# The last expert FFN in spans of four tiles, and its turned rows made inside the join before it

## What was changed

In the join, the row statistics are finished group by group of five tiles, the rows are normalised, turned on TensorE eight tiles behind the products and copied to the buffer of turned rows, and VectorE sums each group; the choice of experts starts from the five sums. The separate block for this goes. The weights of the chosen experts are loaded as soon as the choice is known, each expert's first weights under a semaphore of its own, ahead of the second ones. In the FFN one first product takes four tiles (500 columns, the last span one tile), with two buffers of hidden values for four tiles each, and the second products of four tiles follow each other. The loops on TensorE and ScalarE are written out, and the dummy products ahead of the FFN are 12 and 10 where there were 22 and 12. The diff, cut to its core:

```diff
-def stage_join(c, s, tag, normed, raw, factors, bias, acc):
+def stage_join(c, s, tag, normed, raw, factors, bias, acc, mean, rstd, rows_t):
...
+    RING, GROUPS, KC = 3, T // U, D // 128
+    STATS, NORMAL, TURN, SUM = 2, U + 2, U + 3, 2 * U + 4
+    LAST = T + 2 * U
...
+    ps_t = [c.banks[b][:, 0:KC * P] for b in (2, 3, 4)]
+    rows = raw[:, RING:RING + U, :]
...
+        def norm_stats(g):
+            here = slice(g * U, (g + 1) * U)
+            dve.wait_ge(stats_done, (g + 1) * U)
+            link(V.tensor_tensor(dm[:, :], st[:, here, 1], st[:, here, 4], ALU.subtract))
+            link(V.tensor_tensor(mean[:, here], st[:, here, 1], st[:, here, 4], ALU.add))
+            link(V.tensor_scalar(mean[:, here], mean[:, here], 0.5, None, ALU.mult))
+            link(V.tensor_tensor(dm[:, :], dm[:, :], dm[:, :], ALU.mult))
+            link(V.tensor_tensor(var[:, :], st[:, here, 2], st[:, here, 5], ALU.add))
+            link(V.scalar_tensor_tensor(out=var[:, :], in0=dm[:, :], scalar=D / 4.0, in1=var[:, :], op0=ALU.mult, op1=ALU.add))
+            V.tensor_scalar(var[:, :], var[:, :], 1.0 / D, LN_EPS, ALU.mult, ALU.add).then_inc(var_ready, 1)
+            dve.wait_ge(std_ready, g + 1)
+            link(V.reciprocal(rstd[:, here], std[:, :]))
+
+        def normalise(t):
+            if t >= U:
+                dve.wait_ge(turned, t - U + 1)
+            V.tensor_scalar(rows[:, t % U, :], acc[:, t, :], mean[:, t:t + 1], rstd[:, t:t + 1],
+                            ALU.subtract, ALU.mult).then_inc(normal, 1)
+
+        def sum_up(g):
+            dve.wait_ge(kept, (g + 1) * U)
+            V.tensor_reduce(sums[:, :, g], rows_t[:, :, g * U * P:(g + 1) * U * P], AX.X, ALU.add).then_inc(summed, 1)
+
+        for t in range(LAST + 1):
+            if t < T:
+                dve.wait_ge(multiplied, t + 1)
+                if t >= RING:
+                    dve.wait_ge(added, t - RING + 1)
+                V.tensor_tensor(raw[:, t % RING, :], ps[t % RING], bias, ALU.add).then_inc(biased, 1)
+            if 0 < t <= T:
+                add(t - 1)
+            if STATS <= t < T + STATS:
+                take_stats(t - STATS)
+            g, k = divmod(t - NORMAL, U)
+            if 0 <= g < GROUPS:
+                if k == 0:
+                    for j in range(U):
+                        if j == 0:
+                            norm_stats(g)
+                        if j < 2 or t >= T:
+                            normalise(g * U + j)
+                elif t - k < T and k <= 3:
+                    normalise(g * U + k + 1)
+            g, k = divmod(t - SUM, U)
+            if k == 0 and 0 <= g < GROUPS:
+                sum_up(g)
+
+    @stage.scalar
+    def _(act):
+        def root(g):
+            act.wait_ge(var_ready, g + 1)
+            nc.scalar.activation(std[:, :], var[:, :], ACT.Sqrt).then_inc(std_ready, 1)
+
+        root(0)
         for t in range(T):
-            dve.wait_ge(multiplied, t + 1)
-            if t >= RING:
-                dve.wait_ge(added, t - RING + 1)
-            V.tensor_tensor(raw[:, t % RING, :], ps[t % RING], bias, ALU.add).then_inc(biased, 1)
-            if t:
-                add(t - 1)
-            if t > 1:
-                take_stats(t - 2)
-        add(T - 1)
-        take_stats(T - 2)
-        take_stats(T - 1)
+            g, k = divmod(t, U)
+            if k == 3 and g + 1 < GROUPS:
+                root(g + 1)
+            act.wait_ge(turned, t + 1)
+            nc.scalar.copy(rows_t[:, :, t * P:(t + 1) * P],
+                           ps_t[t % RING].rearrange("p (j r) -> p j r", j=KC)).then_inc(kept, 1)
 
     @stage.tensor
     def _(pe):
-        for t in range(T):
-            pe.wait_ge(*normed.bank_done(min(len(BANKS_OF) - 1, t // BANK_TILES + (1 if t >= 2 else 0))))
+        def turn(t):
+            if t == 0:
+                pe.wait_ge(*normed.bank_done(len(BANKS_OF) - 1))
+            pe.wait_ge(normal, t + 1)
             if t >= RING:
-                pe.wait_ge(biased, t - RING + 1)
-            for n, (left, right) in enumerate(factors):
-                mm = nc.tensor.matmul(ps[t % RING], left[:, t * P:(t + 1) * P], right, start=(n == 0), stop=(n == len(factors) - 1))
-            mm.then_inc(multiplied, 1)
+                pe.wait_ge(kept, t - RING + 1)
+            for j in range(KC):
+                last = nc.tensor.transpose(ps_t[t % RING][:, j * P:(j + 1) * P], rows[:, t % U, j * 128:(j + 1) * 128],
+                                           c.ident[0:P, 0:P])
+            last.then_inc(turned, 1)
+
+        for t in range(T + TURN):
+            if t < T:
+                pe.wait_ge(*normed.bank_done(min(len(BANKS_OF) - 1, t // BANK_TILES + (1 if t >= 2 else 0))))
+                if t >= RING:
+                    pe.wait_ge(biased, t - RING + 1)
+                for n, (left, right) in enumerate(factors):
+                    mm = nc.tensor.matmul(ps[t % RING], left[:, t * P:(t + 1) * P], right, start=(n == 0),
+                                          stop=(n == len(factors) - 1))
+                mm.then_inc(multiplied, 1)
+            if t >= TURN:
+                turn(t - TURN)
 
...
-def stage_pick_experts(c, s, tag, rows_ready, rows_t, router, bias, picked, picked_w):
+def stage_pick_experts(c, s, tag, sums, summed, router, bias, picked, picked_w, loads):
...
+    @stage.sync
+    def _(sp):
+        sp.wait_ge(picked_made, 1)
+        loads.start(sp, picked)
...
-        dve.wait_ge(*rows_ready)
-        link(V.tensor_reduce(mean[:, :], rows_t[:, :, :], AX.X, ALU.add))
+        dve.wait_ge(*summed)
+        link(V.tensor_reduce(mean[:, :], sums[:, :, :], AX.X, ALU.add))
...
-        link(V.tensor_copy(picked[:, :], top_i[0:1, 0:TOPK]))
+        V.tensor_copy(picked[:, :], top_i[0:1, 0:TOPK]).then_inc(picked_made, 1)
...
+class PickedWeights:
...
+        self.w1, self.b1 = sb("w1", [128, TOPK, D // 128, H1]), sb("b1", [128, TOPK, H1 // 128])
...
+    def start(self, sp, picked):
+        w1, w2, b1, b2 = self.given
+        FC = H1 // 128
+        experts = [sp.value_load(picked[0:1, k:k + 1], min_val=0, max_val=EXPERTS - 1) for k in range(TOPK)]
+        for k, e in enumerate(experts):
+            sp.dma_start(self.w1[:, k, :, :], w1[ds(e, 1)].rearrange("a p j h -> (a p) j h")).then_inc(self.w1_in[k], 16)
+            sp.dma_start(self.b1[:, k, :], b1[ds(e, 1)].rearrange("a p j -> (a p) j")).then_inc(self.w1_in[k], 16)
+        for k, e in enumerate(experts):
+            sp.dma_start(self.w2[:, k * FC:(k + 1) * FC, :], w2[ds(e, 1)].rearrange("a p j h -> (a p) j h")).then_inc(self.w2_in, 16)
+            sp.dma_start(self.b2[:, k, :], b2[ds(e, 1), :].broadcast_to([P, D])).then_inc(self.b2_in, 16)
...
-    RING = (0, 1, 2, 0, 1)
-    BACK = (2, 2, 5, 3, 3)
+    WIDE, RING = 4, 3
+    spans = [(a, min(a + WIDE, T)) for a in range(0, T, WIDE)]
...
-    hidden = [sb(f"hidden{k}", [128, F, P]) for k in range(U)]
+    w1_sb, w2_sb, b1_sb, b2_sb = loads.w1, loads.w2, loads.b1, loads.b2
...
-    ps_h = [c.banks[b][:, 0:P] for b in range(4)]
+    ps_h = [c.banks[b][:, 0:WIDE * P] for b in range(4)]
...
-        for k in range(TOPK):
-            e = sp.value_load(picked[0:1, k:k + 1], min_val=0, max_val=EXPERTS - 1)
-            sp.dma_start(w1_sb[:, k, :, :], w1[ds(e, 1)].rearrange("a p j h -> (a p) j h")).then_inc(w1_in, 16)
-            sp.dma_start(b1_sb[:, k, :], b1[ds(e, 1)].rearrange("a p j -> (a p) j")).then_inc(w1_in, 16)
-            sp.dma_start(w2_sb[:, k * FC:(k + 1) * FC, :],
-                         w2[ds(e, 1)].rearrange("a p j h -> (a p) j h")).then_inc(w2_in, 16)
-            sp.dma_start(b2_sb[:, k, :], b2[ds(e, 1), :].broadcast_to([P, D])).then_inc(b2_in, 16)
...
-        act.wait_ge(w1_in, 64)
-
-        def body(g, first):
-            for k in range(U):
-                for f in range(F):
-                    wait_slot(act, up, (g * U + k) * F + f + 1)
-                    nc.scalar.activation(hidden[k][:, f, :], ps_h[f % 4], ACT.Gelu,
-                                         bias=b1_sb[:, f // FC, f % FC:f % FC + 1]).then_inc(gelu_done, 1)
-                if k == 2 and not first:
-                    wait_slot(act, var_ready, g * 2)
-                    nc.scalar.activation(std[:, :], var[:, :], ACT.Sqrt).then_inc(std_ready, 1)
-
-        repeat(act, T // U, body)
-        act.wait_ge(var_ready, T // U * 2)
-        nc.scalar.activation(std[:, :], var[:, :], ACT.Sqrt).then_inc(std_ready, 1)
+        def root(g):
+            act.wait_ge(var_ready, (g + 1) * 2)
+            nc.scalar.activation(std[:, :], var[:, :], ACT.Sqrt).then_inc(std_ready, 1)
+
+        late = {((g * U + U - 1) // WIDE + 2, F // 2): g for g in range(T // U - 1)}
+        for q, (a, b) in enumerate(spans):
+            n = (b - a) * P
+            if q > 1:
+                act.wait_ge(down, spans[q - 2][1])
+            for f in range(F):
+                if q == 0 and f % FC == 0:
+                    act.wait_ge(w1_in[f // FC], 32)
```

(191 more changed lines are left out.)

## The program it belongs to

```python
# the join: node features with two graph results, a residual sum
cat = jnp.concatenate(feats, axis=1)                 # 256 + 128 + 64
x = x + jax.nn.relu(cat @ Wfc + bfc)
# the FFN (B = 1, so all nodes share one choice of two experts)
xf = (x - mean) / sqrt(var + eps)                    # per node
p = softmax(jnp.mean(xf, axis=0) @ Wr + br)          # 8 experts
load = p * N
scale = jnp.where(load > capacity, capacity / load, 1.0)
top_w, top_i = jax.lax.top_k(softmax(p * scale), 2); top_w = softmax(top_w)
y = sum(top_w[k] * (gelu(xf @ W1[e] + b1[e], approximate=False) @ W2[e] + b2[e])
        for k, e in enumerate(top_i))                # W1 256x512, W2 512x256
x = x + layer_norm(y + xf, gamma, beta)
```

## The kernel as it stood

| what | us |
|---|---|
| median of 3 runs | 1989.9 |
| the profiled execution's own time, and its span | 1988.49, 1986.8 |
| join, TensorE's products | 1685.1 to 1745.4 |
| normalise, turn and copy | 1751.5 to 1766.6 |
| mean row reduced | 1766.7 to 1773.3 |
| the two experts known (written as integers) | 1778.1 |
| first weight load issued, last one landed | 1781.6, 1791.8 |
| first products to the end of the last second product | 1791.8 to 1972.5 |
| last group finished, its store, end | 1986.8 |

### Its profile

The page is one execution under the profiler, slowest core; times in us unless marked ns, Lnnn a source line. Parts: engine busy times, 40 slices in busy tenths (PEclk is TensorE's granted clock), DMA queues, the critical chain, the costliest instruction groups (busy, mean ns, idle before and its releaser), DMA issues. The chain is left out here.

```text
span 1986.8 us, 35600 instructions
## 1 busy us (share of the span) xinstructions
PE 1485.9 (75%) x9520; PEld 1149.6 (58%) x9527; DVE 1093.9 (55%) x2238; ACT 660.2 (33%) x1716; POOL 613.0 (31%) x639
## 2 busy tenths in 40 slices
PE   0155424777777788865899999997389989959997
PEld 0043313655555555535799999996255544638996
DVE  8999988888888888975211111111730211452355
ACT  2344412555555222212244444443120100024543
POOL 0133104777777777744222222221000000000000
PEclk9955656899999987875899999999689999879999
DMA  3000002555555455522788888884526173010000
GB/s 125 0 14 26 26 0 69 163 180 170 171 171 168 133 134 135 135 83 85 309 320 309 321 319 309 322 318 159 170 95 206 65 228 121 0 31 19 14 26 26
DMA packets 103482, 281.64 MB, mean 142 GB/s; under 512 B 46054, under 2 KB 60520, under 8 KB 88313
## 3 DMA queue, kind: packets, MB, share of 16 engines
q1 hardware_dynamic: 76842, 208.19, 30.1%
q0 software_dynamic: 26560, 72.49, 12.0%
HBM read 234.37 MB, written 46.24 MB: 141 GB/s over the span
## 5 line engine op out<-in xcount | busy, mean ns | idle before, releaser
L1081 POOL DMA_INDIRECT g0a_got<-support,g0a_idx x440 | 419.0, 952 | 174.9 <-issue 130.4
L1156 PE MATMUL psum<-g0a_got,g0a_hot 128*125 128x256 f32 x880 | 266.2, 434 | 93.9 <-DMA g0a_got<-support,g0a_idx 86.2
L1156 PEld LDWEIGHTS psum<-g0a_got,g0a_hot 128*125 128x125 f32 x880 | 158.7, 201 | 182.1 <-DMA g0a_got<-support,g0a_idx 127.6
L2301 ACT ACTIVATE f0e_hidden<-psum,f_bias 128x128 f32<-128x128 f32 x448 | 160.2, 368 | 187.8 <-PE psum L2323 161.1
L2323 PE MATMUL psum<-f0e_rows_t,f0e_weights 128*128 128x128 f32 x1792 | 214.1, 277 | 9.1 <-ACT f0e_hidden L2301 8.0
L2323 PEld LDWEIGHTS psum<-f0e_rows_t,f0e_weights 128*128 128x128 f32 x1792 | 211.6, 193 | 14.4 <-issue 10.8
L1068 ACT ACTIVATE g0a_hot<-g0a_match,g0a_by 128x125 f32<-128x125 bf16 x440 | 132.2, 385 | 216.9 <-DVE g0a_match L1100 216.8
L2336 PE MATMUL psum<-f0e_weights,f0e_hidden 128*128 128x256 f32 x896 | 202.7, 379 | 0.0
L1810 PE MATMUL psum<-g1s_blocks,g_split 125*128 125x500 f16 (+1 forms) x875 | 179.9, 357 | 5.9 <-DVE g_split L1542 5.4
L2336 PEld LDWEIGHTS psum<-f0e_weights,f0e_hidden 128*128 128x128 f32 x896 | 165.9, 190 | 20.2
L2272 DVE TENSOR_SCALAR f0e_rows_t<-psum,f_gain,f_shift 128x128 f32<-128x128 f32 x112 | 40.8, 406 | 206.2 <-PE psum L2310 206.2
(11 more groups left out here) (425 smaller groups left out, 2252.0 us busy)
## 6 DMA issues: line engine op xcount, KB each, us to landing
f0e_weights<-in_f_w SPq DMA_DIRECT2D x112, 1024.0 KB, 5.0
g1s_blocks<-counts SPq DMA_DIRECT2D x45, 800.0 KB, 4.5
counts<-g1n_blocks SPq DMA_DIRECT2D x25, 800.0 KB
g0a_got<-support,g0a_idx POOLq DMA_INDIRECT x440, 2.8
counts<-g1n_totals SPq DMA_DIRECT2D x196, 32.0 KB
f0e_weights<-backs SPq DMA_DIRECT2D x5, 1120.0 KB
x_now<-in_x SPq DMA_DIRECT2D x1, 3125.0 KB
support<-g_support SPq DMA_DIRECT2D x5, 625.0 KB
```

Of the source, the lines that this page charges most:

```text
L1081: nc.gpsimd.indirect_dma_start(out=got[:, h * H + k, :], out_offset=None, in_=values, in_offset=bass.IndirectOffsetOnAxis(ap=idx[:, h, k:k ...
L1156: mm = nc.tensor.matmul(ps[b], hot[:, k, :], got[:, k, :], start=(e == 0), stop=(e == 1))
L2301: nc.scalar.activation(hidden[:, h, :], ps_h[h % 4], ACT.Gelu, bias=bias1[:, ds(e * HC + h, 1)]).then_inc(gelu_done, 1)
```

## On the chip

The edit saved 0.97% of the run time.

The kernel with the change takes 1971.36 us (median of 4 runs, 1969.45 to 1971.69) where the kernel before, timed beside it, takes 1990.7 us. The ratio is 0.9903, with a 95% interval of 0.9887 to 0.9919. The profiled spans are 1986.8 and 1967.7 us, 19.1 apart, and all of it lies behind the start of the join (1685.08 before, 1684.99 after).

What follows compares the result with a forecast made beforehand. TensorE was taken to bound the join and the FFN, with a serial chain between. FFN minus 10, its end plus 2, join net minus 5, choice and weights minus 7: minus 20, so 1970 us, between 1961 and 1979.

Steps and rivals of the forecast that it cites:

- The FFN's pace: FFN products: 500 columns take about 840 ns, 3.36 us a tile, so the stretch is 170.5 us, minus 10.
- The end: End of the FFN: the last four tiles lack first products between them, hiding VectorE's group finish worse, plus 2 us.
- From the join's last product to the mean row: Behind the join: 28 us becomes about 11, with one fifth of the reduction left after the last copy, minus 17.
- The join's products: Join: some 17 turned tiles between products add 8 us, TensorE's waits for group statistics add 4.
- From the mean row to the first product: Choice and weights: 18.4 us becomes about 11.5 with loads issued at the choice and one expert awaited, minus 7.
- The other side: Join: added waits keep the clock low for 12 tiles more, costing 23 us, time 1993 us; slower was given 0.03.

## Review

### Why the prediction was right in its total and wrong in two of its terms

The prediction was 1970 us, 20 less than before, and the kernel took 1971.4, 19.3 less. Five terms made the sum: three hit, and two missed by 4 to 5 us each in opposite directions, so that the total says more for the prediction than its steps deserve.

**The main cause of the gain** is in two parts of about the same size, 9.3 and 7.8 of the 19.1 us in the profiled executions. The larger is that the normalising, turning (transposing on TensorE) and summing of the rows now run under the join's products: from the start of the join to the mean row it is 79.0 us where it was 88.3. With the same code and the turning put behind the last product it was 87.4, and the kernel was at 0.9938 of the time before and not at 0.9903. The smaller is the FFN: its products take 10.3 us less and its end 2.5 more, and with the FFN's part alone in the kernel before, it took 1983.1 us where that took 1990.3. The last 2.0 us lie between the mean row and the first product.

**The FFN's pace: right.** The step was that 500 columns take about 840 ns and the stretch of products 170.5 us. It took 170.4, with 838 ns for one of the first products (13.41 us for 16). Back at one tile for each weight, in a kernel otherwise unchanged, the stretch was 176.4 us, so the width is worth 6.0 of the 10.3. The reason is small: a float32 product shows as two records, and one record takes 111.6 ns for 125 columns (3.57 us for 32) but 419 for 500, and not four times 111.6, 446. By the Trainium skill, page "TensorE: Matmul & The Clock Gate", section "Back-to-back issue gap", the gap of a single isolated product of N columns is about N/2.4 + 2.5 ns at the full clock, and the section says that this over-counts at large N in a stream. The Trainium skill's page "FP8 and Floating Point Precision", section "TensorE Precision Notes", gives true float32 four passes. With two passes in each record, and the 2.5 counted once for both, which is a reading made to fit and not tested here, that is an estimate of 419.2 ns for 500, 215.8 for 256 and 106.7 for 125. The trace agrees with the estimate for 500 (26.83 us for 64 records, 419.2) and for 256 (13.81 for 64, 215.8), though these records stand in a stream; at 125 the measured 111.6 is 4.9 longer, and no run here shows what takes the rest.

The other 4.3 us are two smaller things. Four times TensorE waited in the kernel before for ScalarE's Gelu in the middle of a tile's first products, so that these took 4.3 us and not 3.57, 3.0 us in all (start, us, what):

```profile
1846.60 1.80 PE psum L2615 x16
1848.92 2.02 PE psum L2615 x16
```

The first tiles were slower by the remaining 1.3 us: the granted clock was 0.81 and then 0.68 in the first 6.2 us of the products, and 1.00 from the first product on with the change and with one tile to a span. That part is of the clock and not of the loop, as the new loop had it too with the loads in their old place and order: its first two spans took 28.76 us, with 0.78 and 0.67 in the first 5.8 us, where the change has 26.83 at 1.00.

**The end: right.** The step was that four tiles of second products in a row hide VectorE's last group finish worse, by 2 us. They are five tiles in a row and not four. From the last product to the end it is 16.8 us where it was 14.3. With one tile to a span it was 14.2 again.

**From the join's last product to the mean row: right.** About 11 us was expected, and it was 11.1.

**The join's products: the direction right, the size off.** The step was 8 us for the turns and 4 for waits, plus 12; measured were 7.6. The term that was mis-sized is TensorE's cost for a turned tile: 0.48 us was read off the busy time of the old block of turns (12.1 us for 25 tiles), where each pair of short records stood mostly apart from other products and showed its whole length, at a granted clock that was 0.66 on average there (1.00 in the join). Between products it overlaps with them. The first two lines are tiles alone, before, the last two are tiles with their turn, after:

```profile
1741.21 1.13 PE L1971 MATMUL psum<-wfc,g_turned 128*125 128x256 f32 x4
1743.33 1.13 PE L1971 MATMUL psum<-wfc,g_turned 128*125 128x256 f32 x4
...
1744.90 0.43 PE L2031 MATMUL psum<-ident,g1p_rows 125*128 125x125 f32 x2
1747.18 0.43 PE L2031 MATMUL psum<-ident,g1p_rows 125*128 125x125 f32 x2
```

A tile with its turn takes 2.28 us where a tile alone takes 2.11, so 17 tiles cost 2.9 us and not 8. The four waits for a group's statistics took 4.7 us in all, about as expected. With the turning one tile later, in one run, the waits went, the products lasted only 2.6 us more than before, and the mean row came 4.7 us sooner than with the change.

**From the mean row to the first product: wrong.** The step was that the first product waits for the first expert's weights and starts 11.5 us after the mean row. The weights were there at 11.5 us, as foretold, but it was not they that held the first product back: it came at 16.5. Two waits did. The block with the choice ends only when the queue that issues the loads is through with all eight, 3.4 us after the choice's last operation, so that TensorE enters the FFN's block at 12.3 us, when the weights are already there. In the change and in the kernel without the dummies it entered 0.5 us after the last issue; with the loads moved out of that block it entered 0.5 us after the choice's last operation. Behind that TensorE makes 12 dummy products in 4.2 us. A third wait is of 1.65 us and lies ahead of the choice: the router's product stood behind 10 dummy products that ran at a granted clock of 0.54 in this execution. In the two single runs that follow they ran at about 0.95 and were through in time; no run shows why. With the loads issued in the FFN's own block the first product came 12.4 us after the mean row, 2.4 sooner than with the early issue when the 1.65 us are taken off. Without the dummies it came at 10.6, 4.3 sooner in the same count, though its first two spans then took 29.5 us in place of 26.8, so that 1.7 us were left of it.

**The other side did not come.** The fear was a low clock through the join. The granted clock was 0.50 (1.2 GHz) in the first 15.9 us of the join's products, as before, and 1.00 (2.4 GHz) from 1700.88 to 1752.92, though TensorE was idle for 4.7 of those 52.0 us.

### What to carry to other kernels

A serial chain of small stages between two long ones can be worth as much as the pace of the long ones (9.3 us against 7.8 here): look for the part of the chain that can run tile by tile under the stage ahead of it, and give it a tile more of distance than seems needed, since one tile too few cost about 5 us of waits here. A transfer issued early gains little when the block that issues it cannot end before its queue has issued everything (here, in one run, the later issue was 2.4 us better), and dummy products that guard the clock are themselves a wait (4.2 us for 2.6): set both against the moment when the data lands. The cost of a short operation is to be read where it stands between others, and not from its record alone.

### What the runs showed of the hardware

- The low clock at the start of the join is not the same in every execution. In the kernel after, its first four tiles took about 4.0 us each, 15.9 us at a granted clock of 0.50 (1.2 GHz), after 3.0 us without work and with TensorE busy all the time from then on; so it was in seven of the eight profiled executions. In the run without dummies ahead of the FFN, whose join is the same code, after the same 3.0 us without work, only the first tile was slow: 3.59 us, and 2.12 for the second. Its timeline has the tiles' first products, with the start in front:

```profile
1691.03 2.07 PE L2041 MATMUL psum<-wfc,g_turned 128*125 128x256 f32 x4 [3.03 <-ACT g_y L1874]
1694.62 1.13 PE L2041 MATMUL psum<-wfc,g_turned 128*125 128x256 f32 x4
1696.74 1.13 PE L2041 MATMUL psum<-wfc,g_turned 128*125 128x256 f32 x4
```

That is some 6 us in one execution, more than several of the effects studied here, and a reason to compare stretches and not single times. This join also began 6.0 us later, so that the whole execution gained nothing by it. No run here shows what makes the difference. By the Trainium skill, "TensorE: Matmul & The Clock Gate", section "What's actually happening", the number of slow products at a kernel's start varies from run to run of the same kernel. The two executions differ in the same way, at a start inside the kernel.

- A turn of 125 rows on TensorE, 0.43 us as a pair of records, adds 0.17 us to a tile when it stands between float32 products.
